# A graph layer on one core: resident pairs of x exchanged two per visit in place of a second plain visit

### Which function is being tuned?

```python
a = adj.astype(jnp.float32)
deg = jnp.sum(a, axis=0)
agg = jnp.einsum('ji,jd->id', a, x) / deg[:, None]
y = jax.nn.relu(jnp.einsum('id,kd->ik', agg, U))
out = layernorm(x + y, axis=-1)          # eps 1e-5, no scale, no shift
```

### Which lines change?

The resident set of x becomes a moving range: visit v of 16 works on pairs 2v to 2v + 15 (modulo 32), pair p at place p modulo 16. Visits v and v + 8 serve the same chunk and together cover all 32 pairs. Each of visits 1 to 14 loads two new pairs, splits and sums them at its steps 6 to 11, and uses them in its last two steps. The second plain visit becomes an ordinary one; the first plain visit takes in 18 pairs. In it the x loads, but for pair 0, are issued by GpSimd between its loads of `adj`, into 8 raw places in place of 4, and GpSimd's waits for x ahead of its first loads of `adj` are gone. The x pairs of later visits are loaded by SyncE. The sums have a buffer of their own, the warm-up has 16 matmuls in place of 10, and the programs of TensorE, GpSimd and SyncE are written out in full where they had loops.

```diff
-    WARM_UP = 10
+    WARM_UP = 16
...
+    FIRST_RAWS = 8
...
-    B12_OWN, B12_RING = 4, 6
...
-    GROUPS = [(0, 1), (1, 1)] + [(p, 2) for p in range(2, PAIRS, 2)]
-    PASS_GROUPS = [[g for g, (p, _) in enumerate(GROUPS) if p // STEPS == i] for i in range(PASSES)]
-    def slots_of(g, ring):
-        pair, count = GROUPS[g]
-        return slice(pair % ring, pair % ring + count)
+    B12_PLACES, B12_RING = 12, 6
+    def pair_of(v, t):
+        return (2 * v + t) % PAIRS
...
+    GROUPS = [(0, 1), (1, 1)] + [(p, 2) for p in range(2, STEPS + 2, 2)]
+    SUMLESS, SPLIT_APART = 2, len(GROUPS) - 1
+    FIRST_SPLITS = SPLITS * SPLIT_APART + 1
+    FIRST_FORMED = len(GROUPS) - SUMLESS
...
+        def first_group(g):
+            pair, count = GROUPS[g]
+            slot = pair % STEPS
+            return Group(slice(slot, slot + count), raw_of(pair, count),
+                         sums[:, pair % 2:pair % 2 + count], (pairs_loaded[g], 16),
+                         SPLITS * min(g, SPLIT_APART), max(g - SUMLESS, 0),
+                         products(0, slot + count - 1, PRODUCTS) if pair >= STEPS else None)
+        def later_group(v, c):
+            slots = slice(2 * c, 2 * c + 2) if isinstance(c, int) else bass.ds(2 * c, 2)
+            return Group(slots, x_later, sums[:, 0:2], (pairs_reloaded, v * 16),
+                         v + (FIRST_SPLITS - 1), v + (FIRST_FORMED - 1), products(v, 1, PRODUCTS))
...
+            def load_first_pairs(g):
+                pair, count = GROUPS[g]
+                if pair >= FIRST_RAWS:
+                    earlier = first_group(group_of(pair + count - 1 - FIRST_RAWS))
+                    pool.wait_ge(t_summed, 3 * earlier.formed + 3)
+                    pool.wait_ge(b_ready, earlier.splits + SPLITS)
+                group = first_group(g)
+                pool.dma_start(raw_tiles(group.raw), columns(pair, count)).then_inc(group.loaded[0], 16)
...
-            for t in range(1, SLOTS):
-                if t <= 3:
-                    pool.wait_ge(*loads_of(t - 1))
-                load_edges(0, t, t, False)
-            for t in range(SLOTS, STEPS):
-                load_edges(0, t, t)
-            with pool.Fori(1, CHUNKS) as c:
+            for t in range(1, STEPS):
+                if t == 1 or t % 2 == 0:
+                    load_first_pairs(group_of(t))
+                load_edges(0, t)
+                if t == STEPS - 2:
+                    load_first_pairs(group_of(STEPS))
+            for v in range(1, VISITS):
                 for t in range(STEPS):
-                    load_edges(c, t, c * STEPS + t)
-            for t in range(STEPS):
-                load_edges(0, STEPS + t, FIRST * STEPS + t)
-            pool.wait_ge(spilled, 16 * CHUNKS)
-            with pool.Fori(1, CHUNKS) as c:
-                for t in range(STEPS):
-                    load_edges(c, STEPS + t, c * STEPS + (FIRST * STEPS + t))
-                    if t == SLOTS - 1:
-                        merge(c - 1, C11, 5)
-                    if t == SLOTS:
-                        merge(c - 1, C21, COMBINES)
+                    load_edges(v, t)
+                    if v > FIRST and t == SLOTS - 1:
+                        pool.wait_ge(spilled, 16 * CHUNKS)
+                        merge(v - FIRST - 1, C11, 5)
+                    if v > FIRST and t == SLOTS:
+                        merge(v - FIRST - 1, C21, COMBINES)
...
+            def load_pairs(v):
+                sp.wait_ge(t_summed, 3 * (FIRST_FORMED + v - 1))
+                sp.wait_ge(b_ready, FIRST_SPLITS + v - 1)
+                sp.dma_start(raw_tiles(x_later), columns(pair_of(v, STEPS), 2)).then_inc(pairs_reloaded, 16)
...
-            for g in PASS_GROUPS[0]:
-                if g == 2:
-                    sp.wait_ge(first_half_loaded, 16)
-                if g > 2:
-                    wait_raw(g - 2 if g > 3 else 1)
-                load_pairs(g)
-            with sp.Fori(0, LAST) as c:
-                spill(c)
-            for k, g in enumerate(PASS_GROUPS[1]):
-                wait_raw(g - 2 if k else g - 1)
-                load_pairs(g)
-                if k == 3:
-                    spill(LAST)
-            wait_raw(len(GROUPS) - 1)
-            for k in range(OUTS):
-                load_x_res(tile_of(k), k)
-            def finish_tiles(c, last=False):
+            first = first_group(0)
+            sp.dma_start(raw_tiles(first.raw), columns(0, 1)).then_inc(first.loaded[0], 16)
+            for v in range(1, FIRST + 2):
+                load_pairs(v)
+                if v == 1:
+                    sp.dma_start(u_sb[:, :, :], u_t_halves).then_inc(u_loaded, 16)
+                    for k in range(OUTS):
+                        load_x_res(tile_of(k), k)
+                if v <= FIRST:
+                    spill(v - 1)
+            for c in range(LAST):
                 for m in range(TILES):
-                    k = m % OUTS
-                    store(c * TILES + m, c * TILES + tile_of(m), k)
-                    if not last or m < TILES - OUTS:
-                        load_x_res((c + (m + OUTS) // TILES) * TILES + tile_of((m + OUTS) % TILES), k)
-            with sp.Fori(0, LAST - 1) as c:
-                finish_tiles(c)
-            finish_tiles(LAST - 1, True)
+                    k, tile = m % OUTS, c * TILES + m
+                    store(tile, c * TILES + tile_of(m), k)
+                    if m == OUTS - 1 and c < LAST - 2:
+                        load_pairs(c + FIRST + 2)
+                    if tile + OUTS < LAST * TILES:
+                        load_x_res((tile + OUTS) // TILES * TILES + tile_of((m + OUTS) % TILES), k)
...
+                        if after_plain and b == P1 and t < STEPS - 2:
+                            pe.wait_ge(t_ready, first_group(group_of(t + 2)).formed + 1)
+                        if b == P1 and t == STEPS - 2:
+                            pe.wait_ge(b_ready, FIRST_SPLITS + v - 1)
+                            pe.wait_ge(t_ready, FIRST_FORMED + v - 1)
...
-                            done = nc.tensor.matmul(acc[b][:, :], t_parts[:, t, part * PRODUCTS + f, :],
+                            done = nc.tensor.matmul(acc[b][:, :], t_parts[:, place_of(v, t), part * PRODUCTS + f, :],
...
-            plain_visit(0, before=False)
-            pe.wait_ge(t_ready, len(PASS_GROUPS[0]))
-            visit(1, 1, after_plain=True)
-            with pe.Fori(2, CHUNKS) as c:
-                visit(c, 1)
-            plain_visit(FIRST)
-            pe.wait_ge(t_ready, len(GROUPS))
-            pe.wait_ge(u_loaded, 16)
-            pe.wait_ge(consts_ready, 2)
-            visit(FIRST + 1, 2, after_plain=True, c_done=0, first=True)
-            with pe.Fori(2, LAST) as c:
-                visit(c + FIRST, 2, c_done=c - 1)
-            visit(VISITS - 1, 2, c_done=LAST - 1, sweep=RING)
+            plain_visit()
+            for v in range(1, VISITS - 1):
+                if v == FIRST + 1:
+                    pe.wait_ge(u_loaded, 16)
+                    pe.wait_ge(consts_ready, 2)
+                visit(v)
+            visit(VISITS - 1, sweep=RING)
...
+                if pair >= B12_PLACES:
+                    act.wait_ge(multiplied, products(0, pair + count - 1 - B12_PLACES, PRODUCTS))
+                nc.scalar.activation(b12_places(pair, count)[:, :, 0, :], group.raw[:, :, RAW_B12, :],
                                      ACT.Copy).then_inc(b_high, 1)
...
-                    if g is not None and t == 6:
-                        split_b12(g)
-                    if g is not None and t == 7:
-                        split_blocks(g)
-                    if g is not None and t == 9:
-                        split_sums(g)
+                    if group is not None:
+                        if t == 7:
+                            split_blocks(group)
+                        if t == 9:
+                            split_sums(group)
...
-            plain_visit(0, before=False)
-            visit(1, after_plain=True)
+            plain_visit()
+            visit(1, later_group(1, 1), after_plain=True)
+            with act.Fori(2, CHUNKS) as c:
+                visit(c, later_group(c, c), c_free=(spilled, c * 16 - 16))
+            visit(FIRST, later_group(FIRST, 0), c_free=(spilled, 16 * LAST))
+            visit(FIRST + 1, later_group(FIRST + 1, 1), c_done=0, first=True, c_free=(spilled, 16 * CHUNKS))
             with act.Fori(2, LAST) as c:
-                visit(c, c_free=(spilled, c * 16 - 16))
-            visit(LAST, g=PASS_GROUPS[1][0], c_free=(spilled, 16 * (LAST - 1)))
-            plain_visit(FIRST, c_free=(spilled, 16 * LAST))
-            visit(FIRST + 1, after_plain=True, c_done=0, first=True, c_free=(spilled, 16 * CHUNKS))
-            with act.Fori(2, CHUNKS) as c:
-                visit(c + FIRST, c_done=c - 1, c_free=(projected, c * TILES - TILES))
+                visit(c + FIRST, later_group(c + FIRST, c), c_done=c - 1, c_free=(projected, c * TILES - TILES))
```

(226 more changed lines are left out.)

63 lines of the change are left out of this document (25 added, 38 removed).

### What does the profiler show before the change?

One profiled execution on the slowest core, in us unless ns is written; L12 is line 12 of the kernel. 1 busy time (PEld: TensorE's weight loads), 2 busy tenths in 40 slices (PEclk: granted clock), 3 DMA queues, 4 the chain that ended last, 5 costly groups with the idle time before them and its releaser, 6 DMA issues. The chain is left out here.

```text
span 919.7 us, 14348 instructions
## 1 busy us (share of the span) xinstructions
PE 898.6 (98%) x3988; PEld 739.8 (80%) x3988; DVE 756.6 (82%) x1133; ACT 651.5 (71%) x884; POOL 204.8 (22%) x287
## 2 busy tenths in 40 slices
PE   7799999999999999999999999999999999999996
PEld 6588888888888888888788888888888888888885
DVE  4676788787979788897775789898898988979887
ACT  5587676666766666676786777786777767777775
POOL 3122213122222213132122212113121131211302
PEclk9899999999999999999999999999999999999999
DMA  8997979979797979899997997999989999899871
GB/s 133 141 147 103 106 71 130 99 108 106 101 105 101 105 105 101 81 157 121 176 142 93 119 151 101 132 140 101 148 111 128 145 95 147 113 125 143 102 182 58
DMA packets 99789, 109.70 MB, mean 119 GB/s; under 512 B 6960, under 2 KB 96560, under 8 KB 98608
## 3 DMA queue, kind: packets, MB, share of 16 engines
q0 software_dynamic: 72352, 76.56, 84.3%
q1 hardware_dynamic: 27136, 32.52, 11.5%
q10 hardware_dynamic: 272, 0.26, 0.1%
HBM read 293.86 MB, written 16.78 MB: 338 GB/s over the span
## 5 line engine op out<-in xcount | busy, mean ns | idle before, releaser
L434 PE MATMUL acc<-s_ring,t_parts 128*128 128x512 f32 x3136 | 736.1, 394 | 0.2 <-ACT s_ring L522 0.2
L434 PEld LDWEIGHTS acc<-s_ring,t_parts 128*128 128x128 f32 x3136 | 587.8, 188 | 124.5 <-DVE s_ring L742 0.8
L742 DVE TENSOR_TENSOR s_ring<-edges 128x1536 fp32r<-128x1536 uint8 x224 | 393.3, 1756 | 105.6 <-PE acc L434 89.5
L530 ACT ACTIVATE s_ring<-edges 128x1024 fp32r<-128x1024 uint8 x224 | 237.2, 1059 | 161.2 <-PE acc L434 90.8
L236 POOL DMA_DIRECT2D edges<-adj x255 | 184.0, 729 | 629.0 <-DVE deg_bytes L751 346.4
L522 ACT ACTIVATE s_ring<-edges 128x1024 fp32r<-128x1024 uint8 x256 | 268.0, 1047 | 10.1 <-DMA edges<-adj 5.2
L398 PE MATMUL acc<-s_ring,t_parts 128*128 128x512 f32 x384 | 102.6, 401 | 10.2 <-ACT s_ring L522 6.4
L751 DVE TENSOR_TENSOR deg_bytes<-deg_bytes,edges 128x512 uint16 (+1 forms) x256 | 107.5, 420 | 1.9
L398 PEld LDWEIGHTS acc<-s_ring,t_parts 128*128 128x128 f32 x384 | 73.7, 194 | 28.3 <-ACT s_ring L522 9.9
L736 DVE TENSOR_TENSOR edges<-edges 128x1024 uint16<-128x1024 uint16 x128 | 87.8, 686 | 6.1 <-DMA edges<-adj 5.2
L571 ACT ACTIVATE x_raw<-rows,neg_mean 128x256 f32<-128x256 f32 x56 | 28.5, 510 | 52.9 <-DVE neg_mean L836 52.9
(11 more groups left out here) (73 smaller groups left out, 326.0 us busy)
## 6 DMA issues: line engine op xcount, KB each, us to landing
edges<-adj POOLq DMA_DIRECT2D x255, 256.0 KB, 10.5
x_raw<-x SPq DMA_DIRECT2D x32, 256.0 KB, 7.8
c_first<-c_sb SPq DMA_DIRECT2D x8, 1024.0 KB, 3.9
x_raw<-x SPq DMA_DIRECT2D x56, 128.0 KB, 7.0
c_sb<-c_first POOLq DMA_DIRECT2D x14, 512.0 KB, 7.3
out<-rows SPq DMA_DIRECT2D x56, 128.0 KB, 5.9
edges<-c_first POOLq DMA_DIRECT2D x1, 1024.0 KB, 9.5
out<-edges SPq DMA_DIRECT2D x8, 128.0 KB, 1.7
```

Source lines behind the costliest of these rows:

```text
L434: done = nc.tensor.matmul(acc[b][:, :], t_parts[:, t, part * PRODUCTS + f, :], s_ring[:, ring, s, :], start=(t == 0 and part == 0), stop=( ...
L530: nc.scalar.activation(s_ring[:, ring, S1:A22 + 1, :], edges[:, slot, 2:5:2, :], ACT.Copy).then_inc(converted, 1)
L742: nc.vector.tensor_tensor(s_ring[:, ring, S3:S4 + 1, :], edges[:, slot, 1:4, :], edges[:, slot, 0:3, :], ALU.subtract).then_inc(subtracted, 1)
```

### How fast was the old version?

| what | us |
|---|---|
| median of 3 runs | 920.42 |
| lowest to highest | 919.74 to 922.48 |
| the profiled execution, its own time | 921.37 |
| span of its profile | 919.7 |
| TensorE busy (matmul) | 898.6 (98%) |
| VectorE busy | 756.6 (82%) |
| ScalarE busy | 651.5 (71%) |
| GpSimd busy | 204.8 (22%) |

### Faster or slower?

The kernel now needs 1.7% more time.

The changed kernel took 935.83 us, median of 4 runs (935.51 to 937.54), against 920.86 us before (four runs; the table above has three): a ratio of 1.0167, 95% interval 1.0149 to 1.0184. It is slower by 15 us. The profiled execution took 937.54 us, with a span of 935.7 us.

A forecast was written before the change was run, and what follows sets the result against it. The prediction took TensorE to bound the kernel wherever the change acts. It summed 920.4 - 7.2 - 1.5 - 2 + 1 = 910.7 us and predicted 910.5 us, range 905 to 916.

The forecast's parts named there:

- what the added groups cost: Fourteen visits forming two pairs: 3.6 us of VectorE work per group, mostly hidden under TensorE; 1 us taken back in all.
- The strongest way to the other side: Six second-pass visits: VectorE's 3.6 us cannot hide and passes whole to TensorE; 22 us back, about 931 us; slower 0.06.
- The second plain visit: Its replacement takes 32 matmuls off TensorE, saving 7.2 us, and removes its wait for ScalarE's copy, 1.5 us.
- The first visit: x loads move to GpSimd's queue, which issues edges without waiting for x: 2 of 11.4 us TensorE idle go.

### Why was the prediction wrong?

The forecast was 910.5 us, a gain of about 10 us; the kernel came out 15 us slower, outside the range.

**The main cause of the outcome** is the place of a new load in an in-order queue. In five second-pass visits SyncE issues the 512 KB load of the next two pairs of x right ahead of the 128 KB load of a residual tile. That tile then lands 13.2 us after its issue; before it took 8.0 us, and loads of its kind 6.8 in the median. VectorE waits 4 to 5 us for it, ScalarE waits for VectorE's mean, and TensorE for ScalarE's conversion; TensorE idles 2 to 3 us each time and then runs below its rate, in four of the five places at a granted clock of 0.72 or 0.50 over the next 6 us. The five visits are 4.0 to 5.0 us longer each, 21.7 us in all, close to what VectorE waits (21.4). The fall of the clock adds little to that: the one visit whose clock stayed at 1.00 lost 4.0 us too. With the two issues exchanged, and nothing else, the tile took 7.1 us and the kernel 915.55. With the load issued by ScalarE's queue, 0.2 us ahead of the same tile, the kernel took 915.31 us. With the load alone added to the kernel before, read by no one, that kernel went from 920.2 to 938.4 us.

The Trainium skill, "DMA: Bandwidth & Descriptors", section "Queues, rings and completion order", says that each DMA engine consumes the descriptors of one queue in ring order and goes round between the queues that have work. The runs agree: behind the 512 KB in the same queue the tile took 13.2 us, beside them in another queue the tiles took 7.9.

**The step that failed: what the added groups cost.** The forecast priced a group by its work on VectorE alone, 3.6 us a visit, and took 1 us in all for it. The price of the work held: its operations last 0.69 and 1.22 us as read before (the two of half size 0.43 each, so that a group is 3.7), and once the load is out of the way VectorE is busy 56.1 of 60 us (56.5 was forecast) while TensorE idles nowhere in that stretch and visits 9 to 14 (of 0 to 15) take 58.3 to 58.9 us, against 58.0 to 58.4 before, 0.6 us more in all six. But a group also brings a load, and this load was in no term of the sum: it was put at nothing without a reason. The diff shows it, between a store and a load of a tile in SyncE's program. The strongest way to the other side that the forecast named lay in the wrong place, too: it had VectorE's work holding TensorE. With that work left out in the second pass and the loads kept, the kernel still took 931.9 us. So 4 us of the loss are due to work that meets a late tile, and the larger part to the load by itself.

**The second plain visit: right.** The forecast took 7.2 us for 32 matmuls fewer and 1.5 us for a wait, 8.7 us. That visit and the one ahead of it take 111.1 us before and 101.8 after, 9.3 us less, or 8.9 if the border is put where TensorE's degree sums have it.

**The first visit: right that TensorE would be fed better, wrong in what remains.** The forecast took 2 us, from pieces of `adj` that arrive earlier. TensorE ended the first visit at 71.8 us in place of 79.5, a gain of 7.7 us. In the first 40 us ScalarE's waits for loads of `adj` stayed as they were (5.2 and 5.3 us), and those for loads of x fell from 7.6 to 3.5 us, so by the trace it is x that comes sooner, not `adj`; no run isolates the two. But the first combining sum of visit 2 came only 0.2 us earlier than before. VectorE and ScalarE formed the sums of pairs 16 and 17, which are wanted 14 steps later, in program order ahead of the first work of the next visit: 4.8 us of idle TensorE, then a granted clock of 0.59 over 76 to 82 us. With the exchange of the two issues and these sums moved into the next visit the kernel took 910.07 us, where the exchange alone gave 915.55. The step that failed here is that the gain was counted within the visit and not at its border. That the kernel with both mended comes out at the 910.5 us of the forecast is chance: visit 2 then starts 5.9 us earlier where 2 were forecast, and 3.2 us are lost in small amounts, 1.8 of them at the end, where 1 was forecast.

**The rest.** In the first pass a visit takes 50.95 us in place of 50.80, 0.8 us in all, and visit 15 with the end takes 1.6 us more, in the kernel with the exchange as well. The 1.6 us lie behind the last computation: a DRAIN at the end of GpSimd's program takes 4.9 us in place of 2.1, and the end of the kernel waits for it, where before it waited for the last store. No run isolates the causes; the programs of three engines written out in full are one candidate for both, and that was not tried.

### What carries over to other kernels?

When a change adds work to a pipeline, list what each piece brings on every queue, loads included, and for each load look at what stands behind it in the same queue and how soon that is wanted. A large transfer without urgency goes behind the small urgent one, or into another queue; here the exchange of two lines was worth 20 us. At the border of two phases, look for work in the program order of the feeding engines that is not wanted until much later.

### What did the runs show of the hardware?

- A 512 KB load issued 0.4 us ahead in the same queue moved the landing of a 128 KB load from 8.0 to 13.2 us. Issued 0.5 us behind it in the same queue it left the landing at 7.1 us, and issued 0.2 us ahead in another hardware queue at about 7.9.
- The clock did not answer to the length of a gap alone. After idle times of 2.13, 2.22 and 2.30 us the granted clock was 0.72 over the next 6 us (543 to 549 us for the first, taken from 0.9 us before its end), after one of 2.15 us it stayed at 1.00, and after one of 3.06 us it was 0.50. In the kernel before, a gap of 1.53 us left it at 1.00. At 0.72 a visit lost 4.1 to 4.4 us and at 1.00 it lost 4.0, so the lower clock cost little here.
- VectorE could be busy 94% of a stretch (56.1 of 60 us) while TensorE was busy for all of it.
